# Early gather turns with rows normed ahead of the adds, two PSUM banks for the sums, and edge tables spread by TensorE

### Which function is being tuned?

```python
def _layernorm(x, axis=-1, eps=1e-05):
    m = jnp.mean(x, axis=axis, keepdims=True)
    v = jnp.var(x, axis=axis, keepdims=True)
    return (x - m) / jnp.sqrt(v + eps)

def _gcn_layer(x, W, b, edge_weight, edge_src, edge_dst):
    support = x @ W
    msgs = support[edge_src] * edge_weight[:, None]
    agg = jax.ops.segment_sum(msgs, edge_dst, num_segments=N_NODES)
    return agg + b

xn = _layernorm(x, axis=-1)
h = elu(_gcn_layer(xn, W1, b1, ...))
h = elu(_gcn_layer(h, W2, b2, ...))
x = x + h + mix(xn)
x = x + ffn(_layernorm(x))
```

### Which lines change?

In the early turns VectorE takes the statistics of the next turn's first two row groups before it adds the sums, not after; ScalarE norms them in that order too. All four groups of turn 0 are normed before the first turn, and `FIRST_LN` falls from 3 units to 2. The first gather's sums alternate between two PSUM banks, so TensorE waits for the adds of the turn before last. The tables `low` and `more` are spread over partitions by a product with ones, where they went through DRAM. ScalarE zeroes the second half of `agg` in four parts between its norms. The register loads of the window starts stand between two steps of statistics.

```diff
-FIRST_LN = 3
+FIRST_LN = 2
+ZERO_PARTS = 4
...
-    def sp_tables(sp):
-        sp.wait_ge(spans_done, 2)
-        sp.dma_start(m.low_dram[:, :], low[:, :]).then_inc(spans_stored, 16)
-        sp.dma_start(m.more_dram[:, :], more[:, :]).then_inc(spans_stored, 16)
-        sp.wait_ge(spans_stored, 32)
-        sp.dma_start(low_all[:, :], m.low_dram.rearrange("(o t) g -> o (t g)", o=1).to_broadcast([P, TURNS * TURN])
-                     ).then_inc(spans_back, 16)
...
+    def pe_tables(pe):
+        pe.wait_ge(spread_done, 2)
+        nc.tensor.matmul(low_all, m.ones[0:TURNS, :], low_spread[:, :, :].rearrange("s t g -> s (t g)"),
+                         start=True, stop=True).then_inc(spans_spread, 1)
+        nc.tensor.matmul(more_bank[0:1, 0:TURNS * 2], m.ones[0:TURNS, 0:1],
+                         more_spread[:, :, :].rearrange("s t c -> s (t c)"),
+                         start=True, stop=True).then_inc(spans_spread, 1)
...
         for j in range(UNIT):
             last = nc.vector.bn_stats(stats[:, s, j, :], tiles[:, j, :])
         last.then_inc(unit_step, 1)
+        values = between() if between is not None else None
         dve.wait_ge(unit_step, c + 1)
...
-    def act_units(act):
+    def act_units(act, zero_part):
         wait_apart(act, eps_set, 1, m.act_passed)
+        tile_root(act, 0)
+        tile_normalise(act, 0)
+        zero_part(1)
+        row_root(act, 0, 0)
+        row_normalise(act, 0, 0)
+        zero_part(2)
+        row_root(act, 0, 1)
+        row_normalise(act, 0, 1)
+        zero_part(3)
+        row_root(act, 0, 2)
+        row_normalise(act, 0, 2)
+        row_root(act, 0, 3)
+        row_normalise(act, 0, 3)
+        tile_root(act, 1)
+        tile_normalise(act, 1)
         wait_apart(act, tables_done, 2, m.act_passed)
-        tile_root(act, 0)
-        tile_root(act, 1)
-        tile_normalise(act, 0)
-        tile_normalise(act, 1)
-        row_root(act, 0, 0)
-        row_root(act, 0, 1)
-        row_normalise(act, 0, 0)
...
-        sums = ps("sums", TURN * KD, WIN).rearrange("p (g k) w -> p g k w", g=TURN)
+        sums_banks = [ctx.enter_context(nc.psum_tensor(f"sums{n}_{layer}", [P, BANK], F32))
+                      for n in range(2 if opens else 1)]
...
                 def turn(i, u):
...
                     dense.dve(dve, i, u, 0)
                     mix.dve(dve, i, u, 0)
-                    if is_open:
+                    if is_open and t:
                         start.row_finish(dve, t, 2)
-                        mix.dve(dve, i, u, 1)
-                        start.row_statistics(dve, t, 3)
-                        mix.dve(dve, i, u, 2)
-                        start.row_finish(dve, t, 3)
-                        dense.dve(dve, i, u, 2)
                     if not before_first(i, u, 1):
                         dve.wait_ge(summed, t)
                         dve.sem_inc(m.passed, 1)
                     take(t + 1, 1 - u)
+                    if is_open and t:
+                        start.row_statistics(dve, t, 3)
+                    mix.dve(dve, i, u, 1)
+                    if is_open and t:
+                        start.row_finish(dve, t, 3)
+                    if not is_open:
+                        dense.dve(dve, i, u, 1)
+                    mix.dve(dve, i, u, 2)
+                    dense.dve(dve, i, u, 2)
                     if is_open:
-                        start.tile_statistics(dve, ln_units_of(t)[0])
+                        before, between = ln_units_of(t)
+                        start.tile_statistics(dve, before)
+                        low = start.row_statistics(dve, t + 1, 0, load_low)
+                        start.tile_finish(dve, before)
+                        start.row_finish(dve, t + 1, 0)
+                        first, end = start.row_statistics(dve, t + 1, 1, load_further)
                     else:
...
                     dve.sem_inc(turn_added, 1)
                     mix.dve(dve, i, u, 3)
                     if is_open:
-                        before, between = ln_units_of(t)
-                        start.tile_finish(dve, before)
-                        start.row_statistics(dve, t + 1, 0)
-                        start.row_statistics(dve, t + 1, 1)
-                        start.row_finish(dve, t + 1, 0)
+                        start.row_finish(dve, t + 1, 1)
                         start.tile_statistics(dve, between)
-                        start.row_finish(dve, t + 1, 1)
                         start.row_statistics(dve, t + 1, 2)
                         start.tile_finish(dve, between)
...
                 def early_turn(i, u):
                     t = 2 * i + u
-                    between = ln_units_of(t - 1)[1] if t else 2
-                    before = ln_units_of(t)[0]
+                    before, between = ln_units_of(t)
                     dense.act(act, i, u, 0, turn_added)
-                    start.tile_root(act, between)
-                    start.row_normalise(act, t, 1)
                     mix.act(act, i, u, 0)
-                    start.row_root(act, t, 2)
-                    start.tile_normalise(act, between)
-                    start.row_normalise(act, t, 2)
+                    if t:
+                        start.row_normalise(act, t, 2)
+                        start.row_root(act, t, 3)
                     mix.act(act, i, u, 1)
-                    start.row_root(act, t, 3)
-                    start.row_normalise(act, t, 3)
+                    if t:
+                        start.row_normalise(act, t, 3)
                     dense.act(act, i, u, 2, turn_added)
                     start.tile_root(act, before)
+                    start.row_root(act, t + 1, 0)
                     start.tile_normalise(act, before)
-                    start.row_root(act, t + 1, 0)
+                    start.row_normalise(act, t + 1, 0)
                     start.row_root(act, t + 1, 1)
-                    start.row_normalise(act, t + 1, 0)
+                    start.row_normalise(act, t + 1, 1)
+                    start.tile_root(act, between)
+                    start.row_root(act, t + 1, 2)
+                    start.tile_normalise(act, between)
...
                     mix.pe(pe, i, u, 0)
-                    if not before_first(i, u, 1):
+                    if opens:
+                        if not before_first(i, u, 2):
+                            wait_apart(pe, turn_added, t - 1, m.pe_passed)
+                    elif not before_first(i, u, 1):
                         wait_apart(pe, turn_added, t, m.pe_passed)
```

More of the change, by code:

```diff
@@ L144, in unit_numbers @@
     add("ln", 0)
+    for g in range(TURN):
+        add("rows", 0, g)
     add("ln", 1)
[L146 to L149, removed]
     for t in range(EARLY):
         before, between = ln_units_of(t)
-        add("rows", t, 3)
+        if t:
+            add("rows", t, 3)
         add("ln", before)
@@ L159, in unit_numbers, with opening @@
     return order
-def opening(nc, m, sb, sem, rows, rows_loaded, dst_rows):
+def opening(nc, m, sb, sem, rows, rows_loaded, dst_rows, low_bank, more_bank):
     start = Memory()
@@ L173, in opening @@
     taken = sb("taken", [TURNS, 1], I32)
[L174 to L177, removed]
+    low_f = sb("low_f", [TURNS, TURN])
+    marks = sb("marks", [TURNS, 2])
+    low_spread = sb("low_spread", [TURNS, TURNS, TURN])
+    more_spread = sb("more_spread", [TURNS, TURNS, 2])
+    low_all = low_bank[:, 0:TURNS * TURN]
+    more_row = more_bank[0:1, 0:TURNS * 2].rearrange("p (t c) -> p t c", c=2)
+    early = sb("early", [1, 1])
     more_f = sb("more_f", [1, TURNS])
@@ L200, in opening @@
     spans_done = sem("spans_done")
-    spans_stored = sem("spans_stored")
-    spans_back = sem("spans_back")
+    spread_done = sem("spread_done")
+    spans_spread = sem("spans_spread")
     step = sem("prepare_step")
@@ L252, in sp_first @@
             load_unit(sp, b)
-    def sp_tables(sp):
-        sp.wait_ge(spans_done, 2)
-        sp.dma_start(m.low_dram[:, :], low[:, :]).then_inc(spans_stored, 16)
-        sp.dma_start(m.more_dram[:, :], more[:, :]).then_inc(spans_stored, 16)
-        sp.wait_ge(spans_stored, 32)
-        sp.dma_start(low_all[:, :], m.low_dram.rearrange("(o t) g -> o (t g)", o=1).to_broadcast([P, TURNS * TURN])
-                     ).then_inc(spans_back, 16)
-        sp.dma_start(m.table[0:1, :, 0:TURN], m.low_dram.rearrange("(o t) g -> o t g", o=1)).then_inc(spans_back, 16)
-        sp.dma_start(more_row[:, :, :], m.more_dram.rearrange("(o t) g -> o t g", o=1)).then_inc(spans_back, 16)
+    def pe_tables(pe):
[5 more added lines that the diff above has]
+                         start=True, stop=True).then_inc(spans_spread, 1)
     def sp_turn(sp, t):
@@ L300, in tiles_of, with statistics @@
         return x_tiles[:, b % LN_SLOTS, :, :]
-    def statistics(dve, c, tiles):
+    def statistics(dve, c, tiles, between=None):
         s = c % SETS
@@ L313, in statistics @@
         last.then_inc(unit_var, 1)
```

(131 more changed lines are left out.)

### What did one profiled run look like?

How to read it: one execution, slowest core, us unless ns; L and a number is a source line. 1 busy time by engine, 2 the same in 40 slices (tenths; PEclk the granted TensorE clock), 3 DMA queues, 4 the chain that set the end, 5 groups by cost and what they waited for, 6 DMA issues and landing times. The chain is left out here.

```text
span 5072.8 us, 87798 instructions
## 1 busy us (share of the span) xinstructions
PE 4119.9 (81%) x24996; PEld 3740.8 (74%) x24997; DVE 2663.8 (53%) x9762; ACT 1049.0 (21%) x3047; POOL 3478.7 (69%) x3763
## 2 busy tenths in 40 slices
PE   3547777778777777769889888899889998689998
PEld 3446777667766767668888888888888887468887
DVE  5654333333333333345677666666666665554444
ACT  6552101001000100011222222222222221241111
POOL 4546777777777777767777777777777777235554
PEclk7667767777777776659999999999999998699999
DMA  5543444444444444434555555555545555322222
GB/s 180 165 132 113 118 119 118 117 119 118 117 118 118 117 118 118 133 99 121 144 148 149 152 151 148 147 145 150 151 144 147 146 149 151 98 73 73 73 73 69
DMA packets 353609, 639.48 MB, mean 126 GB/s; under 512 B 104669, under 2 KB 229470, under 8 KB 353374
## 3 DMA queue, kind: packets, MB, share of 16 engines
q0 software_dynamic: 171648, 468.94, 32.7%
q1 hardware_dynamic: 178086, 155.32, 9.6%
q10 hardware_dynamic: 3744, 13.63, 0.7%
HBM read 548.72 MB, written 88.87 MB: 126 GB/s over the span
## 5 line engine op out<-in xcount | busy, mean ns | idle before, releaser
L524 PEld LDWEIGHTS sums<-sel,rows 128*128 128x128 f32 x13312 | 1918.5, 226 | 855.1 <-DMA rows<-xn,idx 323.2
L524 PE MATMUL sums<-sel,rows 128*128 128x64 f32 x13312 | 1939.9, 310 | 731.7 <-DVEq L702 295.9
L593 POOL DMA_INDIRECT rows<-h,idx x1632 | 1558.2, 955 | 514.1 <-issue 496.7
L593 POOL DMA_INDIRECT rows<-xn,idx x1440 | 1366.8, 949 | 448.2 <-issue 438.3
L532 DVE TENSOR_SCALAR sel<-cols,rel_now,wgt_now 128x64 f32<-128x64 f32 x3360 | 778.7, 339 | 7.8
L538 DVE TENSOR_TENSOR agg<-agg,sums 128x128 f32 x832 | 240.5, 289 | 784.4 <-issue 457.6
L851 DVE TENSOR_TENSOR pre<-z,b_g 128x256 f32<-128x256 f32 x98 | 41.6, 425 | 515.1 <-PE z L846 515.1
L593 POOL DMA_INDIRECT rows<-in_x,idx x192 | 181.9, 947 | 175.4 <-issue 175.4
L2057 PE MATMUL e_hidden_ps<-tokens_t,w 128*128 128x256 f32 x1248 | 278.0, 381 | 0.9 <-ACT tokens_t L2081 0.9
L2069 PE MATMUL y_ps<-w,e_hidden 128*128 128x256 f32 x1248 | 277.1, 380 | 0.0
L1228 PE MATMUL hidden_ps<-xt,w 128*128 128x128 f32 x1568 | 250.3, 283 | 18.5 <-ACT msg_t L1349 18.0
(11 more groups left out here) (228 smaller groups left out, 5157.7 us busy)
## 6 DMA issues: line engine op xcount, KB each, us to landing
rows<-h,idx POOLq DMA_INDIRECT x1632
rows<-xn,idx POOLq DMA_INDIRECT x1440
w<-in_ffn_w SPq DMA_DIRECT2D x16, 1024.0 KB, 7.8
ln_tiles<-in_x SPq DMA_DIRECT2D x26, 512.0 KB, 3.7
xn<-ln_tiles ACTq DMA_DIRECT2D x26, 512.0 KB, 3.1
kv_tile<-xn SPq DMA_DIRECT2D x98, 128.0 KB
h<-h_rows SPq DMA_DIRECT2D x98, 128.0 KB, 2.0
tile<-xn SPq DMA_DIRECT2D x98, 128.0 KB
```

Source lines behind the costliest of these rows:

```text
L524: last = nc.tensor.matmul(sums[:, g, h, :], rows[:, u, k, h * P:(h + 1) * P], sel[:, u, k, :], start=(c == 0), stop=(c == GROUP - 1))
L593: nc.gpsimd.indirect_dma_start(out=rows[:, u, k, :], out_offset=None, in_=source, in_offset=bass.IndirectOffsetOnAxis(ap=of[:, u, k:k + 1] ...
```

### How long did it take before?

| | before |
|---|---|
| time, median of 3 runs | 5081.67 us (5080.75 to 5083.9) |
| the profiled execution's own time | 5074.46 us |
| its span | 5072.8 us |
| busy: PE, DVE, ACT, POOL | 81%, 53%, 21%, 69% |

### What happened to the run time?

New time over old: 0.9881, so faster.

The changed kernel takes 5023.05 us (median; 5016.81 to 5024.26) against 5081.73 us before: ratio 0.9881, 95% interval 0.9864 to 0.9899, which is 58.7 us less.

The account below looks back on a forecast made before the run. GpSimd's row fetches were taken to bound the first gather past the opening; 49 us from 12 early turns and 13 us from an earlier turn 1 sum to 62 us, giving 5020 us, range 4992 to 5048.

Parts of the forecast that it names:

- main cause: First gather: GpSimd binds past the opening, 20.0 us a turn; the change can pay only in 14 early turns, where GpSimd starves.
- 62 us gained by turn 14's first fetch: Start of turn 14's fetch: 49 us from 12 early turns plus 13 us from turn 1's earlier start, all reaching the end.
- The second bank: Later turns of the first gather: a second PSUM bank for the sums gains nothing, as GpSimd's 16 fetches take 20.0 us.
- An earlier turn 1: Opening: tables without the DRAM trip end turn 0 about 5 us sooner, the gap behind it shrinks by 8; 13 us.
- The length of an early turn: Early turns: 23 us, up to 26.5 with dense work, about 24 on average; 4.1 less, times 12 is 49 us.
- The projections: Early turns: they wait for ScalarE's copy, 12 to 15 us after the last products, against 16.3; 10.8 us follow them.
- The slower side: Early turns: statistics ahead of adds delay them over 3 us a turn, moving the projections; 5113 us; slower given 0.03.

### Why was the prediction right?

The forecast was 5020 us with a range of 4992 to 5048; the kernel took 5023.05. Its direction and its main cause held. Terms of its sum were mis-sized, the turns with dense work above all, and they are named below. That the time came within 3 us is in part luck: where the forecast had 62 us gained by turn 14's first fetch, the trace shows 55.0, and 3.4 us of the whole were gained behind the second gather's first fetch, in code that the change leaves alone.

**The cause.** GpSimd's row fetches bound the first gather: 1.25 us a fetch, 0.95 of it busy and 0.30 between two, with no longer gap from 500 to 1700 us, before and after. The Trainium skill, "Perfetto Trace Analysis", section "What 'DMA-bound' means", names a kernel bound on the sequencer that issues its DMAs, whose track is then solid DMA slices that show descriptor generation and not data movement. This trace comes near that: from 500 to 1700 us GpSimd's slices fill 0.95 of every 1.25 us, at a mean DMA share of 0.41.

Before, only the first 14 turns kept GpSimd waiting, 28.1 us a turn against the 20.0 that 16 fetches take, because the next turn's rows were normed behind the adds and the next fetch starts with the next products. With that order put back into the changed kernel, two banks and all else kept, the kernel took 5077.28 us, 54.2 us more, within 0.1% of the kernel before. That is the gain of 58.7 us but for 4.5. The order put back was that of VectorE and ScalarE together, with the loads of the window starts; what each of them gives alone was not tried.

**The second bank.** The forecast held that a second bank for the sums gains nothing in the later turns, where GpSimd sets the pace. Right, and more so than it was put: nothing in the early turns either. With one bank the changed kernel took 5022.57 us against 5023.05. TensorE then waited 2.05 us for the adds in turn 2, and 2.39 us less for ScalarE's copy behind them. The Trainium skill, "Perfetto Trace Analysis", section "Matmuls", advises independent groups of products to rotate through PSUM banks so that emptying one overlaps the next. In this kernel the second bank took that wait of 2.05 us away and left the time where it was, as ScalarE's normed rows in turn 1 and its copy in turn 2 held TensorE in either case.

**An earlier turn 1.** The forecast gave it 13 us: turn 0 ends 5 us sooner, and the gap behind it shrinks by 8. Turn 2's fetch, which starts with turn 1's products, came 11.2 us sooner: 3.1 from the earlier end of turn 0 and 8.05 from the shorter gap. With the tables alone sent through DRAM again, the kernel took 5034.9 us, 11.9 more. That is more than the 3.1 us that turn 0 had gained, because in the new order all of turn 0's rows wait for the tables' work on VectorE: without TensorE's tables turn 2's fetch came at 75.77 us, later than the 74.70 of the kernel before. What norming all of turn 0's rows first and zeroing in parts gave was not tried apart.

**The length of an early turn.** The forecast had 23 us early on, up to 26.5 with dense work, and took 24 as the average: 288 us for 12 turns, 49 less than before. Measured were 24.4 us a turn, 293.1 us for the 12, 43.9 less. The seven turns ahead of the dense work took 22.7 us. The next four took 25.5, 30.2, 29.9 and 26.4 us, 28.0 on average, where "up to 26.5" was put: **this is the term that was mis-sized.** The last took 22.4 us: there ScalarE normed no tile between the adds and its copy, and the projections followed the first products without the wait of 4.1 us that the four turns before it had. Seven turns of 23 us and five of 26.5 would have made 293.5, close to the measured sum by misses that cancel; that is 24.5 on average, and the forecast used 24.

The forecast put nothing for a wait of VectorE's: its bias add of the dense product stood ahead of the next rows' statistics and waited for TensorE. In the two turns of 30 us TensorE's two middle groups of products ran 6.9 us, and VectorE stood 7.7 and 8.0 us at the add; in the turns of 25.5 and 26.4 us, with groups of 3.7 us, it stood 3.6. With that add and its exponential moved behind the statistics, the four turns took 22.5 us each on average, the one with slow groups 22.1 and the one behind it 24.5, and the kernel 4999.42 us. So it was the place of the wait; the clock made it longer.

**The projections.** The forecast put the key-value projections of a turn 12 to 15 us behind the last products of the turn before. Turn 1 showed 12.2, turn 2 only 9.3; by the trace, TensorE had ended turn 1 later and ScalarE had got ahead. From the projections' start to the turn's end the forecast left the 10.8 us of the kernel before; they were 14.8 in turn 1, at the lower clock. The two errors have opposite signs.

**The slower side.** The forecast's strongest way to a slower kernel was that statistics put ahead of the adds delay them by over 3 us a turn and cost 36 us. The delay did not come. Turn 0's adds began 1.9 us behind its last products, where it took 4.2 us before, and in every one of the first 13 turns they began sooner than before: 0.3 to 2.2 us behind the products in place of 3.4 to 4.6, and with dense work 4.7 to 5.7 in place of 6.5 to 8.1. The loads of the window starts, for which VectorE stood idle some 2.5 to 3.5 us just ahead of the adds, now stand between two steps of statistics. That the loads are the reason was read from the trace; moving them alone was not tried.

### What carries over to other kernels?

When one engine paces a loop, look for the turns in which it starves, and follow its wait back to the work that frees it: here norms standing behind an addition that they did not need. A buffer that takes a wait away gains nothing while another wait, of the same instruction or of one close behind it, ends as late. On an engine whose instructions run in the order written, as VectorE's did here, put an operation that waits for a distant product behind the work that others wait for: that one move took the kernel 23.6 us further, and the four turns that it touches most were 21.8 us shorter in its trace.

### What did the runs show of the hardware that was not expected?

TensorE worked closer together in the early turns and was granted no more clock for it. From 60 to 360 us it was busy 196.2 us after and 151.1 before, at a mean granted clock of 0.63 after and 0.64 before. At nearly the same busy time the other kernels were granted more or less: 0.62 with one bank for the sums (201.0 us busy), 0.70 with the tables sent through DRAM (196.4), 0.75 with the dense product taken later (203.9). In five of the changed kernel's early turns the two middle groups ran 6.9 us; before, none took over 4.5. The windows of the changed kernel (length, busy time of TensorE, its weight loads, VectorE, ScalarE and GpSimd, then the granted clock, the DMA share and GB/s) show the two levels:

```profile
50.00:58.00 8.00, 7.48 (x58) 6.92 (x57) 4.99 (x22) 2.64 (x9) 0.00 (x0) 1.00 0.27 85
62.00:66.00 4.00, 3.68 (x16) 3.49 (x16) 3.47 (x17) 2.87 (x9) 1.88 (x2) 0.50 0.51 166
73.00:80.00 7.00, 7.00 (x34) 6.92 (x33) 4.96 (x23) 4.70 (x14) 5.17 (x7) 0.50 0.62 198
...
317.60:321.00 3.40, 3.40 (x32) 3.40 (x31) 0.92 (x3) 2.85 (x7) 2.62 (x3) 1.00 0.84 311
```

The granted clock was 1.00, which is 2.4 GHz, to the end of turn 0; behind a wait of 4.6 us for the rows it was 0.50, 1.2 GHz. In turn 1, after another 3.8 us of waiting for the copy, it was still 0.50 from 73 to 80 us, where TensorE was busy throughout and the same 32 products took 6.9 us in place of 3.7. None of this reached GpSimd's later turns, which kept 1.25 us a fetch.
